# A gather stage's side work: dense halves spread to quad 78, W1 parts two per quad from quad 79

## The chip, the cores and the metric

The kernel runs on one core of one Trainium2 chip. The metric is the device time of one launch in microseconds, the median of three timed runs. One more execution was taken with the hardware profiler; all rows below come from it.

## What is computed

A graph layer on 6250 nodes with 256 features and 100000 edges that are sorted by destination:

```python
for layer in range(6):
    agg = segment_sum(h[src], dst, num_segments=n)
    z = (h + agg) @ W1[layer] + b1[layer]
    z = relu(batchnorm(z, g1[layer], be1[layer]))
    z = z @ W2[layer] + b2[layer]
    z = batchnorm(z, g2[layer], be2[layer])
    h = z if layer == 5 else relu(z)
x = x + h + mix(layernorm(x))      # linear attention over 8 heads, once
x = x + ffn(layernorm(x))          # 8 experts of three matmuls, weighted per node, once
```

The change lies in the sum over the edges and in the product with W1 of layers 1 to 5. The batch norm needs the statistics of all nodes, so a layer's second product starts only when all of W1's results are there.

## The kernel before

**The data.** The nodes' features stand transposed in Z, seven chunks of 896 columns. The edges are cut into 784 tiles of 128, seven units of 112 tiles. Of each unit 50 tiles are *gathered* and 62 tiles are *dense*.

**Gathered tiles.** GpSimd fetches 128 source rows a tile from the table y_table with one indirect DMA (L680). Four tiles make a quad. A unit has 13 quads, the last of only two tiles, so a later layer has 91 quads (n = 0 to 90) and 350 gathers. Four quads have a place at a time (RQ = 4): the gathers of quad n wait until TensorE has used up quad n - 4. A quad then goes through ScalarE (quad_high, L1179: a copy rounded to the matmul's type), VectorE (quad_low, L1448: the rest, rows minus rounded rows, into the place of the raw rows) and TensorE (quad, L839: one matmul a tile with a one-hot matrix that VectorE makes a quad ahead, L1457). Every three or four quads a group ends: VectorE sums its bank (group_rows, L1544), TensorE transposes it (group_columns, L847), VectorE adds it to Z (add_group, L1557).

**Dense tiles.** Layer 0 builds an adjacency matrix for them in 49 blocks, 7 chunks of sources times 7 units, which every later layer reads. SP loads a block, ScalarE casts it in two halves of four and three tiles (cast_half, L1192, three places), TensorE multiplies each half with the chunk's rows (dense_half, L934, 16 or 12 matmuls), and after the second half VectorE adds the block to Z (add_dense, L1571). Once a chunk the rows' rounded copy and its rest are made (high_terms; low_terms, L1441 on VectorE). So a later layer has 98 halves. PRE = 6 of them run ahead of quad 0; the other 92 are spread by halves_at over quads 0 to NDG - 1, one or two behind each quad. All engines follow the same order.

**W1.** Z times W1 is cut into 15 parts of mostly 448 columns (w1_part, L962: eight matmuls into two banks; even and odd parts take turns on two pairs of banks). Part 0 waits until all dense blocks are added; a part also waits for the groups that write its columns, and from part 2 on for the eviction of the last part in the same pair of banks. ScalarE evicts a part one quad later (evict_z1, L1201), VectorE takes its batch norm statistics two quads later (z1_stats, L1575). Before the change, part i runs behind quad W1G + i, so parts 0 to 13 behind quads 75 to 88; part 14 follows quad 90 and its group. Then come the batch norm's coefficients and W2 (L1003).

Each engine runs its instructions in the order in which the program issues them; semaphores tie the engines. VectorE's turn at quad n is: quad_low(n), the one-hots of n + 1, the group that ended at n - 1, the dense adds of the halves at n - 1, add_group of the group that ended at n - 2, z1_stats of n - 2.

Of the kernel before, what the change touches and what calls it, by code (L numbers as in the profile page):

```python
# [4 lines left out]
P = 128  # L5
# [3 lines left out]
def gps_layer(nc, N, E, x, src, dst, dst_next, base, gnn_w1, gnn_w2, gnn_par, mix_par, ffn_w, ffn_par, ffn_wr, ffn_br,  # L9
# [30 lines left out]
    NC = NT // CT  # L40
    YP = (CT + 1) // 2
    CN = CT * P
    HN = CN // 2
# [6 lines left out]
    S = NC  # L50
    ST = ET // S
    GJ = 4
    QS = [0, 3, 6, 9]
# [6 lines left out]
    G1, GD = -(-GS // GJ), -(-AT // GJ)  # L60
    N1 = S * G1
# [3 lines left out]
    BW, BWL = 24, 14  # L65
# [5 lines left out]
    HB = [(0, 17), (17, 33), (33, 49)]  # L71
# [10 lines left out]
    CA = 4  # L82
    NAC = 3
    NL = 3
    PRE, NDG, W1G, W2A = 6, 74, 75, 3
    LG = ET // EJ
    REAL = (E + P - 1) // P
    EPS_LN, EPS_BN, EPS_STD, EPS_FFN = 1e-5, 1e-5, 1e-5, 1e-3
    assert NC * CT == NT and S * ST == ET and TA + TB == CT and GS % PJ == 0 and ST % PJ == 0 and AT % BJ == 0
    assert PAD < HN and HN <= 512 and N - (NT - 1) * P > 0 and UW <= 512 and HB[-1][1] == NT  # L90
    assert all((b - a) * BW <= 512 for a, b in HB) and W1G > NDG and W1G + 2 * NC - 4 >= (S - 1) * G1 + QS[1] + 2
    assert W1G + 2 * NC - 2 < N1 and HN >= P

    TG = [q * GJ for q in QS] + [GS + q * GJ for q in QD]
    assert all(b - a <= 14 and a % PJ == 0 for a, b in zip(TG, TG[1:] + [ST]))
# [13 lines left out]
    with ctx:  # L109
# [225 lines left out]
        W1_PARTS = HALVES + 1  # L335
# [4 lines left out]
        def first_layer(l):  # L340
            return isinstance(l, int) and l == 0
# [107 lines left out]

        def w1_at(l, n):  # L450

            i = n - W1G
            return i if not first_layer(l) and 0 <= i < W1_PARTS - 1 else None

        def w1_rest(l):
            return range(0 if first_layer(l) else W1_PARTS - 1, W1_PARTS)
# [326 lines left out]
        def _(pe):  # L783
# [154 lines left out]
            def w1_part(l, i):  # L938
                x_, n0, n1, h = W1_ORDER[i]
                c = x_ // 2  # L940

                if first_layer(l):
                    if i == 0:
                        pe.wait_ge(s_add, NGR0)
                elif i == W1_PARTS - 1:
                    pe.wait_ge(s_add, groups_before(l) + NGR)
                elif i == W1_PARTS - 2:
                    pe.wait_ge(s_add, groups_before(l) + NGR - 1)
                elif x_ == HALVES - 1:
                    pe.wait_ge(s_add, groups_before(l) + (S - 1) * GPS)  # L950
                elif h == 0:
                    pe.wait_ge(s_add, groups_before(l) + (c + 1) * GPS + 1)
                if i == 0:
                    pe.wait_ge(s_dad, blocks_before(l + 1) * FB)
                    hold(pe, s_w1, (l + 1) * LANES)
                if i >= 2:

                    last = max(k for k in range(i) if W1_ORDER[k][3] == h)
                    pe.wait_ge(s_z1e, l * W1_PARTS + last + 1)
                for fo in range(FB):  # L960
                    for b in range(FB):
                        last = mm(z1_bank(h, fo)[:, 0:n1 - n0], W1[:, b, fo * P:(fo + 1) * P], Zt[:, b, n0:n1],  # L962
                                  start=(b == 0), stop=(b == FB - 1))
                    last.then_inc(s_z1, 1)

            def gather_stage(l):
                general_pass(l)
                for x_ in halves_before(l):
                    dense_half(l, x_)
                for n in range(quads(l)):  # L970
                    quad(l, n)
                    if first_layer(l) and n < N1:
                        for B in builds_at(n):
                            build_adjacency(B)
                    for x_ in halves_at(l, n):
                        dense_half(l, x_)
                    if ends_group(n - 1) is not None:
                        group_columns(l, ends_group(n - 1))
                    if first_layer(l) and set_at(n, MIX_LAG) is not None:
                        mix_products(set_at(n, MIX_LAG))  # L980
                    if w1_at(l, n) is not None:
                        w1_part(l, w1_at(l, n))
                group_columns(l, GROUP_OF[quads(l) - 1])
                for i in w1_rest(l):
                    w1_part(l, i)
                    if first_layer(l) and i == 1:
                        mix_totals()
# [146 lines left out]
        def _(act):  # L1134
# [130 lines left out]
            def gather_stage(l):  # L1265
                if first_layer(l):
                    clear_block(0)
                    for B in range(NBLD):
                        move_adjacency(B)
                        if B % BU == BU // 2 and B // BU + 1 < S:  # L1270
                            clear_block(B // BU + 1)
                        if B % BU == BU - 1:
                            store_block(B // BU)

                    act.wait_ge(s_dmm, NBLD * BC)
                    act.wait_ge(s_doh, DT * 2)
                def half(x_):
                    k = x_ // 2
                    cast_half(l, x_)
                    if x_ % 2 and k % units(l) == 1 and k // units(l) + 1 < NC:  # L1280
                        high_terms(l, k // units(l) + 1)
                high_terms(l, 0)
                if first_layer(l):
                    for n in range(N1, N0):
                        for x_ in halves_at(l, n):
                            half(x_)
                        if set_at(n, 1) is not None:
                            mixing(set_at(n, 1))
                else:
                    for x_ in halves_before(l):  # L1290
                        half(x_)
                    for n in range(N1):
                        quad_high(l, n)
                        for x_ in halves_at(l, n):
                            half(x_)
                        if n > 0 and w1_at(l, n - 1) is not None:
                            evict_z1(l, w1_at(l, n - 1))
                for i in w1_rest(l):
                    evict_z1(l, i)

# [91 lines left out]
        def _(dve):  # L1392
# [219 lines left out]
            def gather_stage(l):  # L1612
                dense = [0]

                def after_half(x_, groups):

                    if x_ % 2:
                        add_dense(l, x_ // 2, groups)
                        dense[0] += FB
                        if x_ // 2 % units(l) == 2 and x_ // 2 // units(l) + 1 < NC:  # L1620
                            low_terms(l, x_ // 2 // units(l) + 1)
                if not first_layer(l):
                    low_terms(l, 0)
                general_pass(l)
                for x_ in halves_before(l):
                    after_half(x_, 0)
                added = 0
                for n in range(quads(l)):

                    if first_layer(l) and n < N1:  # L1630
                        for B in builds_at(n):
                            build_one_hots(B)
                    elif not first_layer(l):
                        quad_low(l, n)
                    if n + 1 < quads(l):
                        one_hots(l, n + 1)
                    if ends_group(n - 1) is not None:
                        group_rows(l, ends_group(n - 1))
                    for x_ in halves_at(l, n - 1) if n > 0 else ():
                        after_half(x_, added)  # L1640
                    if ends_group(n - 2) is not None:
                        add_group(l, ends_group(n - 2), dense[0])
                        added += 1
                    if n > 1 and w1_at(l, n - 2) is not None:
                        z1_stats(l, w1_at(l, n - 2))
                    if first_layer(l):
                        if n == N1:
                            low_terms(l, 0)
                        if set_at(n, 0) == 0:
                            mix_ones()  # L1650
                        if set_at(n, 2) is not None:
                            mix_set(set_at(n, 2), True)
                        if set_at(n, 0) is not None:
                            mix_set(set_at(n, 0), False)
                g = GROUP_OF[quads(l) - 1]
                group_rows(l, g)
                for x_ in halves_at(l, quads(l) - 1):
                    after_half(x_, added)
                if g > added:
                    add_group(l, g - 1, dense[0])  # L1660
                add_group(l, g, dense[0])
                one_hots(l + 1, 0)
                if first_layer(l):
                    mix_sums()
                for i in w1_rest(l):
                    z1_stats(l, i)
                    if first_layer(l) and i == 1:
                        mix_matrix()
# [364 lines left out]
```

## Time and profile before

| | us |
|---|---|
| median of three timed runs | 4827.85 (4826.98 to 4829.82) |
| the profiled execution | 4829.06 |
| its span, first to last instruction | 4827.3 |
| TensorE matmul busy | 4440.5 (92%) |
| GpSimd busy | 3119.4 (65%) |
| VectorE busy | 3032.4 (63%) |
| ScalarE busy | 2667.1 (55%) |

A later layer takes about 560 us (W2 starts at 1455.82 in layer 1 and at 2015.16 in layer 2), 474 of them from the first to the last gather (layer 1). Busy shares are means over stages of quite different limits; times of rows count from the span's start.

### The profile page before, as it was taken

To read this page: it belongs to the slowest core of one execution; us is meant where nothing else is said; L and a number is where in the kernel's file an instruction comes from. 1 tells how busy PE (TensorE), PEld (TensorE's weight loads), DVE (VectorE), ACT (ScalarE), POOL (GpSimd) and SP (SyncE) were. 2 spreads that over 40 slices of the span, in tenths; PEclk is the share of its full clock that TensorE was granted. 3 is DMA by queue.
4 is the path that set the end of the run, shared out by engine and by line. 5 is a ranking of instruction groups with operands and counts; after the bars stand their busy time and mean duration, and the time that the engine had idled before them with its cause. 6 is when DMAs were issued, how large, how long until landed. Compare 5 with 4: busy or idle time off the path is not lost.

```text
span 4827.3 us, 68096 instructions
## 1 busy us (share of the span) xinstructions
PE 4440.5 (92%) x18799; PEld 3230.4 (67%) x18799; DVE 3032.4 (63%) x6892; ACT 2667.1 (55%) x3373; POOL 3119.4 (65%) x3405
## 2 busy tenths in 40 slices
PE   4899899899988999889998999889998899999999
PEld 3666688477755777467764777558784766666665
DVE  6788666456664666556665566646665566666666
ACT  5677533555646565465655556465554255555555
POOL 3777765077772777457772777727774068778786
PEclk6999999999998999999998999999999899999999
DMA  6444653155533554255542555335545100000000
GB/s 210 155 135 153 218 151 102 70 157 167 159 106 116 170 166 143 66 181 156 163 127 102 161 162 151 111 116 164 168 146 185 39 10 8 8 8 8 8 8 8
DMA packets 197145, 560.08 MB, mean 116 GB/s; under 512 B 44306, under 2 KB 63228, under 8 KB 196668
## 3 DMA queue, kind: packets, MB, share of 16 engines
q0 software_dynamic: 109728, 299.78, 21.4%
q1 hardware_dynamic: 79676, 227.39, 13.9%
q10 hardware_dynamic: 7392, 28.90, 1.5%
q8 instruction: 141, 2.31, 0.2%
q14 instruction: 208, 1.70, 0.1%
HBM read 481.66 MB, written 74.24 MB: 115 GB/s over the span
## 4 chain that ended last, share of the span: by engine, by line
PE 62%; POOL 13%; issue 11%; DVE 6%; DMA 4%; ACT 2%; POOLq 0%; DVEq 0%; ACTq 0%; SPq 0%
PE bank L934 23%; PE bank L1101 11%; POOL G L680 7%; PE bank L1110 6%; POOL BIG L680 6%; PE bank L1003 6%; PE bank L839 5%; PE bank L836 5%; DMA G<-y_table,idx 3%; PE bank L882 3%; PE bank L962 1%; DVE Gsp L1448 1%; DVE BIG L1435 1%; ACT Gsp L1179 1%; ACT Z L1153 1%
## 5 line engine op out<-in xcount | busy, mean ns | idle before, releaser
L680 POOL DMA_INDIRECT G<-y_table,idx x1416 | 1463.8, 1034 | 1004.8 <-DMA y_table<-BIG 500.8
L934 PE MATMUL bank<-Ac,Ych 128*128 128x512 f32 x7644 | 1841.0, 395 | 18.9 <-DVE Ych L1441 18.9
L934 PEld LDWEIGHTS bank<-Ac,Ych 128*128 128x128 f32 x7644 | 1455.6, 190 | 329.9 <-DVE Ych L1441 20.1
L680 POOL DMA_INDIRECT BIG<-y_table,idx x870 | 896.2, 1030 | 266.1 <-issue 255.9
L1192 ACT CAST Ac<-BIG 128x2048 fp32r<-128x2048 uint8 (+1 forms) x546 | 912.0, 1686 | 211.8 <-PE bank L934 205.3
L839 PE MATMUL bank<-Gsp,onehot 128*128 128x512 f32 x1750 | 506.3, 410 | 145.6 <-DVE Gsp L1448 145.1
L1571 DVE TENSOR_TENSOR Z<-Z,bank 128x512 f32 x546 | 375.1, 687 | 417.4 <-PE bank L934 375.2
L1457 DVE TENSOR_SCALAR onehot<-iota,rel 128x128 fp32r<-128x128 f32 x2290 | 545.0, 305 | 84.9 <-PE bank L839 53.9
L1938 DVE TENSOR_TENSOR G<-G,bank 128x448 f32<-128x448 f32 x784 | 461.5, 618 | 215.6 <-ACT G L1356 114.1
L839 PEld LDWEIGHTS bank<-Gsp,onehot 128*128 128x128 f32 x1750 | 316.3, 191 | 269.2 <-issue 216.2
L1179 ACT CAST Gsp<-G 128x1024 fp32r<-128x1024 f32 (+1 forms) x230 | 232.6, 1011 | 474.7 <-DMA G<-y_table,idx 474.2
L1361 ACT ACTIVATE G<-G,fsh,fsc 128x448 f32<-128x448 f32 x448 | 334.0, 757 | 250.4 <-DVE G L1938 245.1
L1179 ACT CAST Gsp<-BIG 128x1024 fp32r<-128x1024 f32 (+1 forms) x225 | 229.7, 1021 | 397.3 <-DMA BIG<-y_table,idx 397.1
L1448 DVE TENSOR_TENSOR Gsp<-G,Gsp 128x1024 fp32r<-128x1024 f32 (+1 forms) x230 | 270.7, 1177 | 279.7 <-ACT Gsp L1179 279.7
L1448 DVE TENSOR_TENSOR Gsp<-BIG,Gsp 128x1024 fp32r<-128x1024 f32 (+1 forms) x225 | 267.1, 1187 | 173.4 <-ACT Gsp L1179 172.8
L1257 ACT CAST BIG<-bank 128x384 f32 (+2 forms) x672 | 279.9, 512 | 145.8 <-PE bank L882 137.3
L1110 PE MATMUL bank<-BIG,G 128*128 128x256 f32 x1568 | 347.7, 379 | 2.3 <-ACT G L1361 2.3
L1110 PEld LDWEIGHTS bank<-BIG,G 128*128 128x128 f32 x1568 | 297.8, 190 | 61.1 <-issue 20.4
L1575 DVE BATCH_NORM_STATS2 bst<-Z 128x6 f32<-128x448 f32 (+1 forms) x324 | 183.3, 607 | 200.7 <-ACT Z L1217 179.9
L836 PE MATMUL bank<-G,onehot 128*128 128x256 f32 x1072 | 266.1, 392 | 30.8 <-DMA G<-y_table,idx 30.8
L1003 PE MATMUL bank<-Z,W 128*128 128x448 f32 x672 | 269.6, 565 | 26.8 <-ACT Z L1153 26.8
L882 PE MATMUL bank<-BIG 128*128 128x408 bf16 (+1 forms) x1302 | 262.1, 332 | 21.1 <-ACT BIG L1257 10.8
(222 smaller groups left out, 5330.2 us busy)
## 6 DMA issues: line engine op xcount, KB each, us to landing
BIG<-adjacency SPq DMA_DIRECT2D x273, 448.0 KB, 3.6
BIG<-y_table SPq DMA_DIRECT2D x27, 896.0 KB, 6.0
G<-y_table,idx POOLq DMA_INDIRECT x1416, 2.8
y_table<-BIG SPq DMA_DIRECT2D x25, 896.0 KB, 3.9
adjacency<-BIG ACTq DMA_DIRECT2D x7, 3136.0 KB
BIG<-y_table,idx POOLq DMA_INDIRECT x870
BIG<-in_x SPq DMA_DIRECT2D x14, 896.0 KB, 7.5
y_table<-BIG ACTq DMA_DIRECT2D x7, 896.0 KB, 3.6
```

The source lines that it names most:

```text
L680: nc.gpsimd.indirect_dma_start(out=rows[:, j, :], out_offset=None, in_=y_table, in_offset=bass.IndirectOffsetOnAxis(ap=idx[:, t:t + 1], ax ...
L836: last = mm(group_bank(g)[:, 0:D], onehot[:, q, j, :].bitcast(fp32), rows[:, j, :], start=start, stop=stop)
L839: last = mm(group_bank(g)[:, 0:2 * D], onehot[:, q, j, :], Gsp[n % RQ][:, j, :, :].rearrange("p k f -> p (k f)"), start=start, stop=stop)
L934: last = mm(bank[2 * (k % 2) + b][:, 0:UW], Ych[pos % 2][:, i, s, b * P:(b + 1) * P], Ac[x_ % NAC][:, i - CA * h, :], start=(i == 0 and s ...
L1003: last = mm(bank[2 * h + fo][:, 0:HN], W2[:, b, fo * P:(fo + 1) * P], Zt[:, b, n0:n1], start=(b == 0), stop=(b == FB - 1))
L1101: mm(product_bank(e, second, name)[:, 0:HN], w, x_, start=True, stop=True).then_inc(s_fh, 1)
L1110: last = mm(out_bank(e, k)[:, 0:D], h2T[:, b, k * P:(k + 1) * P], We[:, 2, e, b, :], start=(b == 0), stop=(b == FB - 1))
L1179: nc.scalar.copy(Gsp[n % RQ][:, 0:tiles(n), 0, :], rows[:, 0:tiles(n), :]).then_inc(s_gh, 1)
L1192: nc.scalar.copy(Ac[x_ % NAC][:, 0:t1 - t0, :], Land[k % NL][:, t0:t1, :]).then_inc(s_ac, 1)
L1448: tt(Gsp[n % RQ][:, 0:m, 1, :], gathered(l, n)[0][:, 0:m, :], Gsp[n % RQ][:, 0:m, 0, :].bitcast(fp32), ALU.subtract).then_inc(s_gl, 1)
L1457: last = tsc(onehot[:, n % 2, j, :], iota[:, :], rel[:, t + j:t + j + 1], None, ALU.is_equal)
L1938: tt(to, a, product_bank(e, second, product_)[:, 0:HN], ALU.add).then_inc(s_fv, 1)
```

## The change

The 92 halves are spread over quads 0 to 77 rather than 0 to 73. W1's parts 0 to 12 run behind quads 79 to 85, two at a time (part 12 alone), rather than behind quads 75 to 87; part 13 stays behind quad 88, part 14 at the end. Evictions and statistics keep their distance of one and two quads. Layer 0 is as it was.

```diff
-    PRE, NDG, W1G, W2A = 6, 74, 75, 3
+    PRE, NDG, W1G, W2A = 6, 78, 79, 3
...
         def w1_at(l, n):
-            i = n - W1G
-            return i if not first_layer(l) and 0 <= i < W1_PARTS - 1 else None
+            if first_layer(l):
+                return range(0)
+            if n == N1 - 3:
+                return range(W1_PARTS - 2, W1_PARTS - 1)
+            return range(max(2 * (n - W1G), 0), min(max(2 * (n - W1G + 1), 0), W1_PARTS - 2))
...
-                    if w1_at(l, n) is not None:
-                        w1_part(l, w1_at(l, n))
+                    for i in w1_at(l, n):
+                        w1_part(l, i)
...
-                        if n > 0 and w1_at(l, n - 1) is not None:
-                            evict_z1(l, w1_at(l, n - 1))
+                        for i in w1_at(l, n - 1):
+                            evict_z1(l, i)
...
-                    if n > 1 and w1_at(l, n - 2) is not None:
-                        z1_stats(l, w1_at(l, n - 2))
+                    for i in w1_at(l, n - 2):
+                        z1_stats(l, i)
```

## Rows read from the trace of the kernel before

**Rows 1.** The page: busy us of each engine (share); the first group.
```profile
PE 4440.5 (92%) x18799; PEld 3230.4 (67%) x18799; DVE 3032.4 (63%) x6892; ACT 2667.1 (55%) x3373; POOL 3119.4 (65%) x3405
...
L680 POOL DMA_INDIRECT G<-y_table,idx x1416 | 1463.8, 1034 | 1004.8 <-DMA y_table<-BIG 500.8 <-issue 419.0 <-PE bank L836 42.7
```

**Rows 2.** Chain of waits, 1335 to 1460 us (layer 1), shares by line.
```profile
by line: issue 29.4%; POOL G L680 20.1%; POOL BIG L680 18.9%; PE bank L934 7.3%; DMA G<-y_table,idx 4.8%; PE bank L839 3.9%; PE bank L1003 3.9%; DVE Gsp L1448 2.5%; PE bank L962 2.4%; ACT Gsp L1179 1.7%; DVE bmv L1675 0.9%; ACT Z L1153 0.6%
```

**Rows 3.** GpSimd's waits, 993 to 1442 us: us in total, times, longest.
```profile
POOL G L680 <- PE bank L839: 7.9, 6, 6.4
POOL BIG L680 <- PE bank L839: 1.5, 5, 0.3
```

**Rows 4.** Busy (count) by window, quads 4 to 73 of layers 1 to 5.
```profile
993.58:1360.02 366.44, 354.13 (x1569) 289.30 (x1568) 230.04 (x483) 215.91 (x161) 284.19 (x270) 1.00 0.53 160
...
sum 1842.84, PE 1786.23 PEld 1457.83 DVE 1148.24 ACT 1082.62 POOL 1429.86; mean PE 357.25 PEld 291.57 DVE 229.65 ACT 216.52 POOL 285.97
```

**Rows 5.** The same for quads 74 to 78 (18 gathers), five layers.
```profile
sum 117.19, PE 100.20 PEld 70.17 DVE 68.12 ACT 44.29 POOL 89.76; mean PE 20.04 PEld 14.04 DVE 13.62 ACT 8.86 POOL 17.95
```

**Rows 6.** The same for quads 79 to 90 (46 gathers), five layers.
```profile
sum 289.31, PE 251.81 PEld 131.09 DVE 189.13 ACT 118.59 POOL 220.62; mean PE 50.36 PEld 26.22 DVE 37.83 ACT 23.72 POOL 44.12
```

**Rows 7.** GpSimd's timeline, layer 1: start, us, instruction [idle before <-releaser].
```profile
1373.78 1.35 POOL L680 DMA_INDIRECT G<-y_table,idx  x1 [0.30 <-issue]
...
1382.01 0.95 POOL L680 DMA_INDIRECT BIG<-y_table,idx  x1 [0.30 <-issue]
...
1385.75 0.95 POOL L680 DMA_INDIRECT BIG<-y_table,idx  x1 [0.30 <-issue]
```

**Rows 8.** VectorE's timeline, the same stretch.
```profile
1373.10 1.22 DVE L1448 TENSOR_TENSOR Gsp<-BIG,Gsp 128x1024 fp32r<-128x1024 f32 x1
1374.23 0.95 DVE L1457 TENSOR_SCALAR onehot<-iota,rel 128x128 fp32r<-128x128 f32 x4
...
1385.84 1.23 DVE L1448 TENSOR_TENSOR Gsp<-BIG,Gsp 128x1024 fp32r<-128x1024 f32 x1 [3.11 <-ACT Gsp L1179]
...
1388.37 1.14 DVE L1575 BATCH_NORM_STATS2 bst<-Z 128x6 f32<-128x448 f32 x2
```

**Rows 9.** L1441 (low_terms) by window, quads 4 to 73, five a layer.
```profile
sum 1842.84, DVE 50.53; mean DVE 10.11
```

**Rows 10.** TensorE's timeline, quads 73 to 75 and 78 of layer 1.
```profile
1364.98 6.53 PE L934 MATMUL bank<-Ac,Ych 128*128 128x512 f32 x28
1371.35 1.07 PE L839 MATMUL bank<-Gsp,onehot 128*128 128x512 f32 x4
...
1374.46 1.17 PE L839 MATMUL bank<-Gsp,onehot 128*128 128x512 f32 x4 [1.81 <-DVE Gsp L1448]
...
1387.21 1.16 PE L839 MATMUL bank<-Gsp,onehot 128*128 128x512 f32 x4 [0.22 <-DVE Gsp L1448]
1388.50 0.44 PE L847 MATMUL bank<-ident,G 128*128 128x128 f32 x2
1388.78 3.17 PE L962 MATMUL bank<-Z,W 128*128 128x448 f32 x8
```

**Rows 11.** Chain of waits, layer 0's end: ten W1 parts in a row.
```profile
852.12 30.19 PE bank L962 x80
```

**Rows 12.** ScalarE's timeline, layer 1: a part's evictions; quad 90's cast.
```profile
1378.67 0.97 ACT L1201 COPY Z<-bank 128x448 f32<-128x448 f32 x2 [0.71 <-PE bank L962]
...
1443.25 0.62 ACT L1179 CAST Gsp<-BIG 128x512 fp32r<-128x512 f32 x1 [0.88 <-DMA BIG<-y_table,idx]
```

**Rows 13.** VectorE's timeline at quad 90 of layer 1.
```profile
1443.39 1.10 DVE L1575 BATCH_NORM_STATS2 bst<-Z 128x6 f32<-128x426 f32 x2
1444.41 0.67 DVE L1448 TENSOR_TENSOR Gsp<-BIG,Gsp 128x512 fp32r<-128x512 f32 x1
```

**Rows 14.** By window, last gather to W2, layers 1 and 2 (PEclk after POOL).
```profile
1441.47:1455.82 14.35, 6.02 (x16) 3.89 (x16) 8.63 (x24) 3.27 (x9) 0.00 (x0) 0.59 0.11 30
2002.74:2015.16 12.42, 3.86 (x16) 2.44 (x16) 8.63 (x24) 3.25 (x9) 0.00 (x0) 0.96 0.13 35
```

More of the change, by code:

```diff
@@ L90, in gps_layer @@
     assert PAD < HN and HN <= 512 and N - (NT - 1) * P > 0 and UW <= 512 and HB[-1][1] == NT
-    assert all((b - a) * BW <= 512 for a, b in HB) and W1G > NDG and W1G + 2 * NC - 4 >= (S - 1) * G1 + QS[1] + 2
-    assert W1G + 2 * NC - 2 < N1 and HN >= P
+    assert all((b - a) * BW <= 512 for a, b in HB) and W1G > NDG and W1G + NC - 2 >= (S - 1) * G1 + QS[1] + 2
+    assert W1G + NC < N1 - 3 and HN >= P
     TG = [q * GJ for q in QS] + [GS + q * GJ for q in QD]
```

## Prediction, made before the changed kernel was run

> **What bounds the kernel now.** I read the page first. TensorE is busy 92% of the span, GpSimd 65%, and the page's first group is the gather on GpSimd [rows 1]. Those shares are averages, so next I took the stage that the change touches, the gather stage of a later layer, and asked the chain of waits over its end (layer 1, last quads and first W2 products). More than two thirds of that chain are gathers and the "issue" time between them (20.1 + 18.9 + 29.4%), the dense matmuls have 7.3% and the W1 products 2.4% [rows 2]. GpSimd's waits in the whole stage say the same: TensorE held it up for 7.9 + 1.5 us, 6.4 of which is one wait at the stage's start, while TensorE works off the six halves ahead of quad 0 [rows 3]; the other ten are about 0.3 each, the issue time that stands before every gather anyhow. That start is left as it is: halves_at gives one half to each of quads 0 to 3 in both versions. So from quad 4 to quad 90 GpSimd runs without a stop and sets the stage: 0.95 + 0.30 = 1.25 us for a gather, 5.0 for a quad of four.
>
> Nothing that TensorE does faster shows in the time by itself, then. But the gathers are not all 0.95 us. In quads 4 to 73 the 270 gathers take 285.97 us a layer against 270 x 0.947 = 255.7, a stretch of 30.3 us; in quads 74 to 78 it is 17.95 - 18 x 0.947 = 0.9, in quads 79 to 90 44.12 - 46 x 0.947 = 0.6 [rows 4 to 6]. The timeline shows where it comes from. The gather that starts at 1373.78 takes 1.35 us; it starts inside quad_low's subtraction (1373.10, 1.22 us). The gather at 1385.75 takes 0.95, and there the subtraction starts 0.09 us after it [rows 7, 8]. In the last quads each quad_low follows its own gathers at a fixed distance and starts just behind a gather's start, so nothing is hit. A quad that TensorE, ScalarE or VectorE hold up falls at any phase. Five low_terms of 2.02 us (50.53 us in 25) in the dense stretch can hit too [rows 9]; if a gather starts halfway into each, that is 5 us. The other 25 us over 70 quads are 0.36 us a quad.
>
> TensorE is nearly full in that stretch: busy 357.25 of 368.57 us, idle 11.3 [rows 4]. It is late for most quads, and lateness is what costs stretch.
>
> **The change part by part.** No instruction is added or dropped: 98 halves and 15 W1 parts a layer as before. The moved steps issue no DMA. SP's block loads wait for casts and follow the halves, at most four quads later, and the next layer's loads wait for stages behind this one.
>
> (a) *Dense halves over 78 quads instead of 74.* A pair of halves is 28 matmuls in 6.37 us (1364.98 to 1371.35) and a quad 0.92 [rows 10]. The 92 halves are 3.96 us a quad before and 3.75 after. The work taken out of the stretch up to quad 78 is the four W1 parts of quads 75 to 78. Ten parts take 30.19 us in layer 0, 3.02 each [rows 11], so 12.1 us of TensorE's time a layer. If TensorE set the end, the layer would be 12.1 shorter; if quad_low's phase has nothing to do with lateness, 0. Between them: a quad with one half takes 0.92 + 3.18 = 4.1 us against 5.0 of gathers, so a quad that is on time idles 0.9 and saves its 0.36 of stretch. The 12.1 us are used up by the idle time and by the shorter stage: 12.1 / (0.9 + 0.36) = 9.6 more quads on time, 9.6 x 0.36 = 3.5 us. I take -3.5 a layer.
>
> Here the Trainium skill has a rule. The rows show the subtraction at 1.22 and 1.23 us whether it starts before or behind a gather, and the gather 0.4 longer when it starts second [rows 7, 8]. "SBUF — State Buffer", section "SBUF: two separate sides", says that a VectorE operation with two SBUF inputs and a GpSimd one take the shared port pair as a lock, and the one that comes second blocks until the other ends. Half of that agrees with the rows. By the rule an untimely subtraction costs on average half its length, 0.61; the gain would be 12.1 / 1.51 x 0.61 = 4.9, the cost in (b) about 0.7 more, and the sum 4 us lower in all.
>
> (b) *W1 parts two a quad from quad 79.* Set T to the end of quad 78's last gather (1382.01 + 0.95); quad 78 is on TensorE 4.25 us later, at 1387.21 [rows 7, 10]. The dense work now ends with one half at quad 76 and two at quad 77, which has only two tiles. Quad 76 is on time at T - 3.25. Quad 77 follows 4.1 later (T + 0.85, arrival T - 0.75), quad 78 after 0.46 + 6.37 (T + 7.7, arrival T + 4.25). Quad 79 follows 3.1 later, as quad 75 follows quad 74 now (1371.35 to 1374.46, held by quad_low behind the last add_dense): T + 10.8. From there a quad is 0.92 + 2 x 3.02 = 6.96, and 0.28 more at the two group ends (1388.50 to 1388.78, after which W1 goes on) [rows 10]. Quad 85 starts at T + 10.8 + 6 x 6.96 + 0.56 = T + 53.1 and is done at T + 54.2.
>
> Behind it waits the ring of four: the gathers of quad 89 wait for quad 85. Now they start at T + 10 x 5.0 + 0.3, with 0.6 of stretch T + 50.9. So 3.4 us are lost a layer, all at the end where nothing covers them. The same six late quads also stretch gathers (6 x 0.36 = 2.2), but ahead of that wait, which swallows it; what comes behind it I put at 0.4. Together +3.8. Bounds: +3.0 if quad 79 is on time, +5.5 if the stretch is 0.7 a quad and tops the wait. The part 13 at quad 88, quads 89 and 90 and the last W1 part stay in place; by then TensorE has caught up (T + 59.4 at quad 88).
>
> Is something else slower than 6.96? VectorE has a subtraction 1.23, one-hots 0.95 and four bn_stats 2.3, 4.5 together, and a group's sums in one quad of three; ScalarE two pairs of evictions, 1.94, and a cast of at most twice the half one's 0.62, 3.2 together [rows 8, 12]. Neither. A part's eviction is due two parts later, so 0.97 lies beside a part of 3.02.
>
> (c) *The end.* VectorE runs the two bn_stats of part 12 (1443.39, 1.10 us) ahead of quad 90's subtraction at 1444.41, while its cast ended at 1443.87 [rows 12, 13]. Part 12 now runs at quad 85 and that delay goes: -0.5 a layer; at least 0, at most 0.54.
>
> Sum: -3.5 + 3.8 - 0.5 = -0.2 a layer, -1 over five layers. The profiled execution took 4829.06 us (span 4827.3 and 1.8 around it), 1.2 above the median of 4827.85. 4829.06 - 1 is 4828; beside the median it is 4827, which I predict: no change. (About 0.2%, 9.7 us, is what this kernel's measurement can tell from none.)
>
> **Rivals.**
> *More quads fall into step.* If on-time quads use less idle time than 0.9, the same 12.1 us free more of them. For: at 30 us there is far more stretch to win than 3.5. Against: a pair of halves (6.37 + 0.92) always makes the next quad late by over 2 us, and there are still 14 of them. With 8 won in (a): -4.7 x 5 = -24, 4803. It decides from 5.5 on.
> *The ring wait isn't paid back.* Slower: stretch depends on the casts and the add_dense around quad_low, not on how full TensorE is, so (a) gives 0 and quad 89's gathers wait 3.8 us: +3.3 x 5 = +16, 4844. For: in quads 4 to 73 the stretch is there although TensorE still idles 11.3. Against: in quads 74 to 78, half relieved, it is down to 0.2 a quad [rows 5]. It decides when (a) gives under 1.4.
> *ScalarE's order becomes the bound in the tail.* A pair's evictions stand between two casts; should each quad take 1 us more than 6.96, the wait grows by 6: +30, 4857. The busy sums speak against it.
> *The clock at the layer's end.* From the last gather to W2 layer 1 takes 14.35 us at a granted clock of 0.59, layer 2 12.42 at 0.96 [rows 14]: part of it at 1.2 rather than 2.4 GHz, after quads with waits of 1 to 2 us between them. Three of the five layers are of the slow kind. All five would be +4 (4831), none -6 (4821). "TensorE: Matmul & The Clock Gate", section "HAM oscillation — how this bites in real kernels", says that waiting between bursts brings the half clock back; by that rule quads 89 and 90, which stand alone as before, would bring it in either kernel.
>
> **How the numbers follow.** No change 0.44 (it takes in the clock). More quads in step 0.28, ring wait not paid back 0.20, ScalarE's order 0.04; 0.04 for a gain that I see no place for. So faster 0.32, same 0.44, slower 0.24. The likeliest alone spans 4818 to 4837. For 8 in 10 the range goes to 4808 (most of the faster rival) and to 4844 (the ring wait unpaid).
>
> **What would show it.** Right: W1 parts in pairs, about 7 us between quads 80 and 85; a GpSimd wait for TensorE of about 2 us ahead of quad 88's and 89's gathers, which is not there now; stretch over quads 4 to 78 down from 31 to about 28 us a layer, and TensorE idle up there by 8; quad 90's subtraction straight behind its cast. Wrong: gathers that never wait at the end, so the pairs are cheaper than worked out; a stretch unchanged, or halved; an end at the half clock in all five layers.

## The result and the profile after

The changed kernel is slower: 4857.48 us (median of 8 runs, 4852.85 to 4867.17) against 4827.41 for the kernel before beside it (8 runs, 4824.07 to 4834.02). The ratio is 1.0063 with an interval of 1.0052 to 1.0074, 30 us. The profiled execution took 4852.9 us, 23.8 more than the one of before. Lines after the edit are three higher than before (the gather is L683); the rows of a run below have that run's own line numbers, up to three higher.

The page shows as many instructions on each engine as before [rows 1], and busy times that hardly moved:

```profile
span 4851.2 us, 68096 instructions
...
PE 4446.7 (92%) x18799; PEld 3245.6 (67%) x18799; DVE 3032.3 (63%) x6892; ACT 2660.8 (55%) x3373; POOL 3123.5 (64%) x3405
```

So the difference is in waits and in stretch. The windows of the changed kernel, cut as in [rows 4 to 6, 14], say where: quads 4 to 73, 74 to 78, 79 to 90, the last gather to W2, and last a stretch of layer 1's end (PEclk stands after POOL).

```profile
sum 1823.11, PE 1719.29 PEld 1391.99 DVE 1117.87 ACT 1038.17 POOL 1411.11; mean PE 343.86 PEld 278.40 DVE 223.57 ACT 207.63 POOL 282.22
...
sum 118.05, PE 115.35 PEld 94.82 DVE 78.39 ACT 79.57 POOL 90.62; mean PE 23.07 PEld 18.96 DVE 15.68 ACT 15.91 POOL 18.12
...
sum 318.34, PE 292.58 PEld 172.24 DVE 202.52 ACT 123.22 POOL 247.28; mean PE 58.52 PEld 34.45 DVE 40.50 ACT 24.64 POOL 49.46
...
1445.49:1462.19 16.70, 10.13 (x29) 7.34 (x27) 7.98 (x24) 2.91 (x8) 0.00 (x0) 0.70 0.07 25
2010.45:2029.86 19.41, 10.76 (x28) 7.88 (x28) 10.25 (x29) 2.90 (x8) 0.00 (x0) 0.59 0.07 23
...
sum 84.56, PE 45.47 PEld 32.88 DVE 46.72 ACT 14.54 POOL 0.00; mean PE 9.09 PEld 6.58 DVE 9.34 ACT 2.91 POOL 0.00
...
1446.60:1452.00 5.40, 4.95 (x13) 3.55 (x11) 1.27 (x4) 1.17 (x3) 0.00 (x0) 0.60 0.02 8
```

A fifth of each sum is a layer's mean. Quads 4 to 78 went from (1842.84 + 117.19) / 5 = 392.0 to 388.2 us, quads 79 to 90 from 57.9 to 63.7, the end from 13.6 to 16.9. That is -3.8 + 5.8 + 3.4 = +5.4 a layer, 27 over five.

The same row takes the gathers' time apart. The 46 gathers of quads 79 to 90 need 46 x (0.947 + 0.30) = 57.4 us. GpSimd's busy time above 46 x 0.947 = 43.6 is stretch; what is then left of the window is waiting. Before: stretch 0.6, waiting 0. After: stretch 49.5 - 43.6 = 5.9, and waiting 63.7 - 49.5 - 13.8 = 0.4. The same sum for the 288 gathers of quads 4 to 78 gives a stretch of 31.2 before and 27.6 after.

The chain of waits of layer 1, 1335 to 1465 us (as [rows 2]), has turned over: the gathers' 20 + 19% have become 3%, TensorE's products three quarters.

```profile
by line: PE bank L965 35.2%; PE bank L937 25.7%; PE bank L842 12.1%; issue 5.1%; DMA BIG<-y_table,idx 4.0%; DVE Gsp L1451 3.3%; PE bank L1006 2.6%; ACT Gsp L1182 1.9%; POOL BIG L683 1.8%; POOL G L683 1.3%; ACT Z L1204 1.2%; PE bank L850 1.0
```

Yet GpSimd's waits from 1000 to 1446 us (as [rows 3], without the stage's start) name TensorE with nothing but the 0.3 us that stand before every gather (in layers 2, 4 and 5 one wait, ahead of quad 89, has 1.1):

```profile
POOL BIG L683 <- PE bank L842: 4.3, 14, 0.3
POOL G L683 <- PE bank L842: 2.1, 7, 0.3
```

Four timelines of layer 1's end show the rest: TensorE (quads 85 to 90 are the L842 rows, the L965 row at 1446.65 is part 13), ScalarE, VectorE and GpSimd. Columns are start, us, instruction, and in brackets the idle time before it and who ended it.

```profile
1433.03 1.43 PE L842 MATMUL bank<-Gsp,onehot 128*128 128x512 f32 x4
1434.69 3.25 PE L965 MATMUL bank<-Z,W 128*128 128x448 f32 x8 [0.23 <-ACT Z L1204]
1437.42 1.43 PE L842 MATMUL bank<-Gsp,onehot 128*128 128x512 f32 x4
1441.29 1.17 PE L842 MATMUL bank<-Gsp,onehot 128*128 128x512 f32 x4 [2.43 <-DVE Gsp L1451]
...
1444.81 2.04 PE L842 MATMUL bank<-Gsp,onehot 128*128 128x512 f32 x4 [1.79 <-DVE Gsp L1451]
1446.65 3.62 PE L965 MATMUL bank<-Z,W 128*128 128x256 f32 x8
1449.70 1.85 PE L842 MATMUL bank<-Gsp,onehot 128*128 128x512 f32 x4
1452.34 0.70 PE L842 MATMUL bank<-Gsp,onehot 128*128 128x512 f32 x2 [0.79 <-DVE Gsp L1451]
```

```profile
1433.58 0.97 ACT L1204 COPY Z<-bank 128x448 f32<-128x448 f32 x2 [2.04 <-PE bank L965]
1434.43 1.06 ACT L1182 CAST Gsp<-BIG 128x1024 fp32r<-128x1024 f32 x1
1437.97 0.97 ACT L1204 COPY Z<-bank 128x448 f32<-128x448 f32 x2 [2.48 <-PE bank L965]
1438.82 1.06 ACT L1182 CAST Gsp<-BIG 128x1024 fp32r<-128x1024 f32 x1
1439.77 1.06 ACT L1182 CAST Gsp<-G 128x1024 fp32r<-128x1024 f32 x1
...
1450.30 0.65 ACT L1204 COPY Z<-bank 128x256 f32<-128x256 f32 x2 [5.41 <-PE bank L965]
1450.83 0.63 ACT L1182 CAST Gsp<-BIG 128x512 fp32r<-128x512 f32 x1
```

```profile
1428.36 1.23 DVE L1451 TENSOR_TENSOR Gsp<-G,Gsp 128x1024 fp32r<-128x1024 f32 x1 [2.21 <-ACT Gsp L1182]
...
1435.52 1.23 DVE L1451 TENSOR_TENSOR Gsp<-BIG,Gsp 128x1024 fp32r<-128x1024 f32 x1 [2.70 <-ACT Gsp L1182]
...
1439.91 1.22 DVE L1451 TENSOR_TENSOR Gsp<-BIG,Gsp 128x1024 fp32r<-128x1024 f32 x1 [0.27 <-ACT Gsp L1182]
...
1443.46 1.20 DVE L1451 TENSOR_TENSOR Gsp<-G,Gsp 128x1024 fp32r<-128x1024 f32 x1
...
1451.50 0.69 DVE L1451 TENSOR_TENSOR Gsp<-BIG,Gsp 128x512 fp32r<-128x512 f32 x1 [4.13 <-ACT Gsp L1182]
```

```profile
1428.79 1.62 POOL L683 DMA_INDIRECT BIG<-y_table,idx  x1 [0.30 <-issue]
...
1435.71 1.85 POOL L683 DMA_INDIRECT G<-y_table,idx  x1 [0.30 <-issue]
...
1440.37 1.59 POOL L683 DMA_INDIRECT G<-y_table,idx  x1 [0.30 <-issue]
...
1443.51 1.96 POOL L683 DMA_INDIRECT BIG<-y_table,idx  x1 [0.30 <-issue]
```

Read down in time. Behind the last pair the cast of quad 86 (1434.43) stands on ScalarE behind a part's eviction, that of quad 87 (1438.82) behind part 12's. Their subtractions follow at 1435.52 and 1439.91, and that of quad 88 at 1443.46; TensorE waits 2.43 and 1.79 us for the last two. Each of these subtractions has just begun when a gather starts, and that gather takes 1.6 to 2.0 us instead of 0.95. Quad 88 comes to TensorE at 1444.81, beside the last gathers, and part 13 behind it. Behind those two waits the granted clock is 0.60 (1446.60 to 1452.00, more at 1.2 than at 2.4 GHz), and part 13 takes 3.62 us (1.99 in the kernel before). Its eviction stands ahead of quad 90's cast on ScalarE: the cast starts at 1450.83, 5.4 us after the gathers' end (1.8 before). On TensorE part 13 stands ahead of quads 89 and 90. In the kernel before it was done before the gathers ended at 1441.47:

```profile
1439.30 1.99 PE L962 MATMUL bank<-Z,W 128*128 128x256 f32 x8
1443.23 1.21 PE L839 MATMUL bank<-Gsp,onehot 128*128 128x512 f32 x4 [1.94 <-DVE Gsp L1448]
1445.23 1.19 PE L839 MATMUL bank<-Gsp,onehot 128*128 128x512 f32 x2 [0.79 <-DVE Gsp L1448]
```

In this layer TensorE waits 0.79 us for quad 90's subtraction in either kernel. In the changed one it no longer waits for quad 89's: part 13 fills that time and more.

### The profile page after: what moved, and what is told of

It is laid out like the page before. It is cut to its first block, busy times and chain, and to the rows that moved or that the text cites. A ratio compares the mean times of both kernels' runs of the same rounds, so it can differ in the third digit from the quotient of the medians.

```text
span 4851.2 us, 68096 instructions
## 1 busy us (share of the span) xinstructions
PE 4446.7 (92%) x18799; PEld 3245.6 (67%) x18799; DVE 3032.3 (63%) x6892; ACT 2660.8 (55%) x3373; POOL 3123.5 (64%) x3405
## 4 chain that ended last, share of the span: by engine, by line
PE 66%; POOL 10%; issue 9%; DVE 6%; DMA 5%; ACT 3%; DVEq 0%; POOLq 0%; ACTq 0%; SPq 0%
PE bank L937 22%; PE bank L1104 11%; PE bank L1113 6%; PE bank L1006 6%; PE bank L965 5%; PE bank L842 5%; POOL G L683 5%; PE bank L839 4%; POOL BIG L683 4%; DMA G<-y_table,idx 3%; PE bank L885 3%; DVE Gsp L1451 2%; DMA BIG<-y_table,idx 1%; DVE BIG L1438 1%; ACT Gsp L1182 1%
## 5 line engine op out<-in xcount | busy, mean ns | idle before, releaser
L683 POOL DMA_INDIRECT G<-y_table,idx x1416 | 1447.0, 1022 | 1022.2 <-DMA y_table<-BIG 514.6
L683 POOL DMA_INDIRECT BIG<-y_table,idx x870 | 917.7, 1055 | 265.0 <-issue 242.8
L842 PE MATMUL bank<-Gsp,onehot 128*128 128x512 f32 x1750 | 521.9, 420 | 165.6 <-DVE Gsp L1451 164.9
L842 PEld LDWEIGHTS bank<-Gsp,onehot 128*128 128x128 f32 x1750 | 321.8, 194 | 273.2 <-issue 219.9
```

The lines of the kernel that those rows point to most:

```text
L683: nc.gpsimd.indirect_dma_start(out=rows[:, j, :], out_offset=None, in_=y_table, in_offset=bass.IndirectOffsetOnAxis(ap=idx[:, t:t + 1], ax ...
L842: last = mm(group_bank(g)[:, 0:2 * D], onehot[:, q, j, :], Gsp[n % RQ][:, j, :, :].rearrange("p k f -> p (k f)"), start=start, stop=stop)
```

## The experiments

The theory: the pairs make the quads from 79 on late; a late quad is paid in stretch or in the wait for the ring of four, and at the end through the order on ScalarE. The rivals: the dense halves of quads 74 to 77 do the harm; part 13's place alone does it; the half clock does it. From x4 on most kernels also cut the subtraction that stretches the gathers. Of each kernel's stage these are the means a layer, in us, worked out from the windows of its profiled execution as above; each ratio is against the kernel before on the same chip:

| kernel | quads 4 to 78 (stretch) | quads 79 to 90 (stretch, waiting) | end | median | ratio to before |
|---|---|---|---|---|---|
| before | 392.0 (31.2) | 57.9 (0.6, 0) | 13.6 | 4827.41 | |
| after | 388.2 (27.6) | 63.7 (5.9, 0.4) | 16.9 | 4857.48 | 1.0063 [1.0052, 1.0074] |
| x1 | 393.1 (32.1) | 63.8 (3.8, 2.6) | 16.8 | 4871.28 | 1.0073 [1.0056, 1.0089] |
| x2 | 391.2 (30.5) | 63.7 (3.6, 2.7) | 14.0 | 4856.60 | 1.0048 [1.0031, 1.0064] |
| x3 | 388.4 (27.8) | 64.3 (6.6, 0.3) | 14.3 | 4853.89 | 1.0041 [1.0028, 1.0054] |
| x4 | 377.2 (16.7) | 59.0 (1.7, 0) | 14.1 | 4770.86 | 0.9870 [0.9852, 0.9888] |
| x5 | 378.7 (17.8) | 63.2 (0.6, 5.3) | 19.1 | 4819.32 | 0.9971 [0.9960, 0.9981] |
| x6 | 379.2 (18.2) | 61.8 (4.5, 0) | 14.7 | 4793.35 | 0.9917 [0.9895, 0.9939] |
| x7 | 389.2 (28.5) | 62.8 (5.5, 0) | 14.3 | 4840.30 | 1.0017 [1.0004, 1.0029] |
| x8 | 374.3 (13.6) | 62.0 (4.7, 0) | 14.0 | 4773.46 | 0.9874 [0.9851, 0.9897] |
| x9 | 374.9 (14.1) | 58.8 (1.5, 0) | 13.8 | 4755.91 | 0.9854 [0.9837, 0.9871] |
| x10 | 373.5 (13.0) | 59.3 (2.0, 0) | 14.1 | 4752.49 | 0.9844 [0.9829, 0.9860] |
| x11 | 384.8 (23.5) | 57.7 (0.4, 0) | 14.3 | 4792.10 | 0.9926 [0.9912, 0.9940] |

**x1, the pairs alone.** The changed kernel with the dense halves back on quads 0 to 73. W1's parts stay where the change has them, written as a table.

```diff
-    PRE, NDG, W1G, W2A = 6, 78, 79, 3
+    PRE, NDG, W1G, W2A = 6, 74, 79, 3
...
+        W1_AT = {79: [0, 1], 80: [2, 3], 81: [4, 5], 82: [6, 7], 83: [8, 9], 84: [10, 11], 85: [12], 88: [13]}
...
```

> The dense halves end at quad 73 as before; the W1 parts run in pairs behind quads 79 to 85 and part 13 behind quad 88, as after. Theory (the backlog of the pairs is worked off too slowly before the layer's end): pairs alone bring the whole loss and miss the dense gain of 3.8 us a layer; gathers of quads 79 to 90 about 63 us a layer (before 57.8, after 63.6), from the last gather to W2 about 16.5 (13.6, 16.9), so +8 a layer and about 4867. Rival (the two halves behind the short quad 77 make quad 79 late, and that is the loss): quad 79 is on time here, the end is 14 or less and the time 4827 to 4840.

Measured 1.0073. The windows of quads 4 to 78 and 79 to 90:

```profile
sum 1965.52, PE 1867.90 PEld 1515.46 DVE 1213.34 ACT 1122.42 POOL 1524.08; mean PE 373.58 PEld 303.09 DVE 242.67 ACT 224.48 POOL 304.82
...
sum 319.02, PE 271.86 PEld 150.28 DVE 185.68 ACT 121.51 POOL 237.00; mean PE 54.37 PEld 30.06 DVE 37.13 ACT 24.30 POOL 47.40
```

The last twelve quads and the end cost what they cost after the whole change; quads 4 to 78 give nothing back. So the pairs are the loss, and the spread halves do no harm: the first rival falls. By the windows the spread halves gain 4 to 5 us a layer. The timed runs don't resolve that: the two intervals overlap.

**x2, the pairs early.** Halves to quad 73, pairs behind quads 75 to 79, none behind 80 to 82, single parts behind 83 to 85 and 88. The schedule is a table here too, as in x3, x6, x7, x8 and x10.

```diff
-    PRE, NDG, W1G, W2A = 6, 78, 79, 3
+    PRE, NDG, W1G, W2A = 6, 74, 79, 3
...
+        W1_AT = {75: [0, 1], 76: [2, 3], 77: [4, 5], 78: [6, 7], 79: [8, 9],
+                 83: [10], 84: [11], 85: [12], 88: [13]}
         def w1_at(l, n):
...
+            return () if first_layer(l) else W1_AT.get(n, ())
```

> The dense halves end at quad 73; parts 0 to 9 in pairs behind quads 75 to 79, 10 to 13 singly behind quads 83, 84, 85 and 88. Theory: the same five pairs, but the backlog of about 9 us is gone by quad 83; the end is 13 to 13.6 us as before and quad 90's cast follows its landing by 1.8 us; what is left is stretch of the gathers, 0.7 us for each late quad, 3 to 5 a layer: 4840 to 4850. Rival (pairs in themselves, their four bn_stats and evictions, spoil the end): the end stays near 16.9 and the time near 4857.

Measured 1.0048, slower than expected. The end is cured (quad 88 is on TensorE 3.2 us before the last gather ends), with part 13 in the same place. But quads 79 to 90 are as long as with the late pairs: stretch 47.19 - 43.56 = 3.6 and, by the same sum, waits of 2.7.

```profile
sum 318.64, PE 255.57 PEld 144.64 DVE 204.77 ACT 114.05 POOL 235.97; mean PE 51.11 PEld 28.93 DVE 40.95 ACT 22.81 POOL 47.19
...
sum 69.96, PE 35.94 PEld 24.66 DVE 38.62 ACT 16.49 POOL 0.00; mean PE 7.19 PEld 4.93 DVE 7.72 ACT 3.30 POOL 0.00
```

The lateness outlives the pairs that made it: quad 85, six quads behind the last pair, still comes 5.8 us later than before. No window of this study in which pairs run ahead of quad 85 without a cut of the subtraction stays under 62 us.

**x3, part 13 at the end.** The changed kernel, with part 13 ahead of part 14 rather than behind quad 88.

```diff
+        W1_AT = {79: [0, 1], 80: [2, 3], 81: [4, 5], 82: [6, 7], 83: [8, 9], 84: [10, 11], 85: [12]}
...
         def w1_rest(l):
-            return range(0 if first_layer(l) else W1_PARTS - 1, W1_PARTS)
+            return range(0 if first_layer(l) else 13, W1_PARTS)
```

> As after, but part 13 follows quad 90 and its group, ahead of part 14. Theory (quad 90's cast waits behind the eviction of the late part 13): the cast follows the gathers' end by 2 us rather than 6.3, and part 13's own 1.8 to 3 us come behind quad 90 instead; the end is 15 to 16 us rather than 16.9 and the time 4848 to 4855. Rival (the half clock at the end is the cost, whatever the order): the end is 17 or longer, and the time 4857 or more.

Measured 1.0041, in the range given. ScalarE's timeline at layer 1's end (the gathers end at 1447.51):

```profile
1449.33 0.62 ACT L1180 CAST Gsp<-BIG 128x512 fp32r<-128x512 f32 x1 [2.47 <-DMA BIG<-y_table,idx]
1454.51 0.65 ACT L1202 COPY Z<-bank 128x256 f32<-128x256 f32 x2 [4.57 <-PE bank L963]
```

Quad 90's cast waits for its own gather again and starts 1.82 us behind it; the eviction comes later. The end falls from 16.9 to 14.3, although part 13 itself now lies in it. So part 13's place is shown as the cause of most of the longer end. That is 2.6 of the 9.2 us which the change loses a layer behind quad 78, so the second rival falls too. x3 moves the part on TensorE and its eviction on ScalarE at once, so the run doesn't tell the two orders apart. The rows of the changed kernel do in part: TensorE waits 0.79 to 1.15 us in the five layers for quad 90's subtraction, and more than that ScalarE's order can't have cost directly. The third rival falls as the main cause: the low clock is there in x3 too (0.56 from 1443.20 to 1449.00), and its end is short.

**x4, the subtraction cut by tiles, in the kernel before.** One VectorE instruction a tile instead of one a quad.

```diff
-                m = tiles(n)
-                tt(Gsp[n % RQ][:, 0:m, 1, :], gathered(l, n)[0][:, 0:m, :], Gsp[n % RQ][:, 0:m, 0, :].bitcast(fp32),
-                   ALU.subtract).then_inc(s_gl, 1)
+                for a in range(0, tiles(n), 1):
+                    b = min(a + 1, tiles(n))
+                    last = tt(Gsp[n % RQ][:, a:b, 1, :], gathered(l, n)[0][:, a:b, :],
+                              Gsp[n % RQ][:, a:b, 0, :].bitcast(fp32), ALU.subtract)
+                last.then_inc(s_gl, 1)
```

> The kernel before with quad_low cut into one subtraction a tile (four of a quarter of the columns). Theory (a gather that starts inside a subtraction waits until that one ends): a gather waits at most about 0.4 us, so of the 25 us of stretch a layer some 7 are left; TensorE, which idles only 11 us in quads 4 to 73, then sets the pace, so 8 to 11 us a layer are won: 4770 to 4790. Rival (the lock is handed on from one subtraction to the next, or the stretch has another cause): stretch stays above 25 us a layer and the time at 4827 or a little more, for VectorE's extra instructions.

Measured 0.9870: 61 us faster, by an edit that gives VectorE more instructions. The window of quads 4 to 78:

```profile
sum 1886.24, PE 1862.32 PEld 1520.60 DVE 1274.29 ACT 1126.13 POOL 1446.96; mean PE 372.46 PEld 304.12 DVE 254.86 ACT 225.23 POOL 289.39
```

The window is 14.8 us shorter a layer, and 14.5 of it is the stretch that went (31.2 to 16.7): stretch, and not TensorE, set its length. More stretch is left than the 7 us of the forecast; five gathers a layer that low_terms hold are 5.1 of it.

**x5, the same cut in the changed kernel.** The diff is that of x4.

> The changed kernel with quad_low cut into one subtraction a tile. Theory (the pairs' backlog costs the end whatever the stretch is): quad 85 still starts 53 us after quad 78's last gather, quad 89's gathers wait for it by 2 to 3 us, the end is near 17 us; against this, TensorE no longer has W1 parts in quads 75 to 78 and was the bound of the cut kernel, so quads 4 to 78 take about 368 us rather than 377: 4750 to 4765. Rival (the end is late only because stretched gathers and late quads feed each other): with little stretch the end is 14 us and the gathers of quads 79 to 90 take 59, so 4725 to 4740.

Measured 0.9971, 48 us slower than x4: the forecast missed by 54 us or more. GpSimd's waits from quad 79 to 90 of layer 1, and the windows of quads 79 to 90 and of the end:

```profile
POOL G L683 <- PE bank L842: 5.0, 3, 2.4
POOL BIG L683 <- PE bank L842: 2.3, 3, 1.7
```

```profile
sum 316.10, PE 291.07 PEld 172.61 DVE 205.44 ACT 121.36 POOL 220.83; mean PE 58.21 PEld 34.52 DVE 41.09 ACT 24.27 POOL 44.17
...
sum 95.63, PE 54.60 PEld 38.50 DVE 57.16 ACT 16.17 POOL 0.00; mean PE 10.92 PEld 7.70 DVE 11.43 ACT 3.23 POOL 0.00
```

Here the ring wait of my prediction stands in the open: 1.7, 2.2 and 2.4 us ahead of quads 87, 88 and 89. Without stretch it is 5.3 a layer, with stretch 0.4, and the window is 63.2 or 63.7: the one swallows the other. The gain of the spread halves is gone as well (378.7 against x4's 377.2), which fits a gain in stretch alone.

**x6, a smoother order, with the cut.** One or two parts a quad, quads 79 to 88.

```diff
+        W1_AT = {79: [0, 1], 80: [2, 3], 81: [4], 82: [5, 6], 83: [7], 84: [8], 85: [9, 10],
+                 86: [11], 87: [12], 88: [13]}
```

> Dense halves to quad 78, quad_low cut, and W1's parts spread so that the backlog is used up by quad 88 (pairs behind quads 79, 80, 82 and 85, single parts behind 81, 83, 84, 86, 87, part 13 behind 88). Theory: quads 4 to 78 about 368 us as with the cut alone plus the spreading, gathers of quads 79 to 90 59 to 60, end 14: about 4728. Rival (two parts a quad cost as such): the end is 16 or more, about 4745 or more.

Measured 0.9917, far from the forecast. The end is cured (14.7), the ring wait is gone, quads 79 to 90 still take 61.8 us with a stretch of 4.5, and quads 4 to 78 gain nothing over x4. In these last quads the cut often doesn't help: over the five layers 33 gathers start in one of the first two pieces, and 19 of them are held to the end of the fourth, 3.7 of the 4.5 us a layer. One of them (VectorE's four pieces, GpSimd's gather):

```profile
1418.48 1.41 DVE L1450 TENSOR_TENSOR Gsp<-G,Gsp 128x256 fp32r<-128x256 f32 x4
1418.69 2.01 POOL L681 DMA_INDIRECT BIG<-y_table,idx  x1 [0.30 <-issue]
```

In x4, over quads 4 to 90, it is 9 of 183. Why the hold passes from piece to piece in x6 stays open.

**x7, the smoother order without the cut.**

> The same spread of W1's parts without the cut. Theory: dense stretch 3.8 us shorter a layer than before, as after; late quads from 79 to 88 still stretch the gathers by 2 to 4; end 13 to 14 as before: 4820 to 4835. Rival (the dense halves behind quads 74 to 77 make the loss): near 4850.

Measured 1.0017, above the forecast. The windows of quads 79 to 90 and of the end:

```profile
sum 313.89, PE 303.14 PEld 179.87 DVE 205.48 ACT 122.18 POOL 245.17; mean PE 60.63 PEld 35.97 DVE 41.10 ACT 24.44 POOL 49.03
...
sum 71.59, PE 29.92 PEld 19.13 DVE 43.19 ACT 16.44 POOL 0.00; mean PE 5.98 PEld 3.83 DVE 8.64 ACT 3.29 POOL 0.00
```

No wait, an end of 14.3, and still a stretch of 5.5. TensorE is busy 60.6 of 62.8 us. In the kernel before it had 57.9 - 50.4 = 7.5 us free in these quads, and four parts more need 12. In both layouts, this one and that of the change, they make the quads late.

**x8, x6 with low_terms cut by tiles too.**

```diff
-                tt(Ych[pos % 2][:, :, 1, :], Rb[row_buffer(pos)], Ych[pos % 2][:, :, 0, :].bitcast(fp32),
-                   ALU.subtract).then_inc(s_sl, 1)
+                for t in range(CT):
+                    last = tt(Ych[pos % 2][:, t, 1, :], Rb[row_buffer(pos)][:, t, :],
+                              Ych[pos % 2][:, t, 0, :].bitcast(fp32), ALU.subtract)
+                last.then_inc(s_sl, 1)
```

> As the smooth spread with the cut, and low_terms too is cut into one subtraction a tile. Theory: of the five low_terms' 5 us of stretch a layer 4 go; where GpSimd sets the pace of quads 4 to 78 that is 2 to 4 us a layer: 4710 to 4725. Rival (TensorE sets the pace, so nothing is gained): as without it, 4728.

Measured 0.9874. The total missed as x6's did; against x6 it is 20 us less, and quads 4 to 78 are 4.9 us a layer shorter, the 5 us that the prediction put down to low_terms.

**x9, the kernel before with both cuts; x10, both cuts and a mild form of the change** (halves to quad 75, parts 0 to 13 behind quads 77 to 88, two behind 80 and 83); **x11, the kernel before with the subtraction in two pieces.**

```diff
-    PRE, NDG, W1G, W2A = 6, 78, 79, 3
+    PRE, NDG, W1G, W2A = 6, 76, 79, 3
...
+        W1_AT = {77: [0], 78: [1], 79: [2], 80: [3, 4], 81: [5], 82: [6], 83: [7, 8], 84: [9],
+                 85: [10], 86: [11], 87: [12], 88: [13]}
```

That is x10's order; x9 has the cuts of x4 and x8 alone. x11 has x4's with a step of two tiles:

```diff
+                for a in range(0, tiles(n), 2):
+                    b = min(a + 2, tiles(n))
```

> The kernel before (dense to quad 73, one W1 part a quad) with quad_low and low_terms both cut into one subtraction a tile. Theory (GpSimd sets the pace also with the cut, TensorE only just keeps up): the five low_terms give back up to 5 us a layer in quads 4 to 78, so 372 to 374 us there and 4750 to 4760. Rival (TensorE is the bound once quad_low is cut): quads 4 to 78 stay at 377 and the time at 4771, and GpSimd waits for quads that TensorE has not used up.

> Both cut, dense halves to quad 75, W1 one part a quad from quad 77 with two pairs (behind quads 80 and 83), part 13 behind 88. Theory (what a pair delays is made good within two quads, so neither ring nor end suffers, and TensorE has a little more room in the dense quads): quads 4 to 78 at 372 to 374, gathers of quads 79 to 90 59 to 60.5, end 14: 4750 to 4765, within 10 us of the kernel without the spreading. Rival (every quad that is late stretches gathers, pair or not): gathers of quads 79 to 90 at 62 and 4770 or more.

> The kernel before with quad_low cut in two (two tiles each). Theory (a gather waits for the rest of the one subtraction it started in): a hit costs at most 0.55 instead of 1.1, so the stretch of quads 4 to 78 lies between the uncut 31.5 and the four-way 16.8 us a layer, near 21 to 24, and the time at 4785 to 4805. Rival (only the number of instructions counts, not their length): like the uncut one, 4827 or more.

Measured 0.9854, 0.9844 and 0.9926, all three where they were expected. Quads 4 to 78 of x11, x9 and x10, in this order:

```profile
sum 1924.08, PE 1876.92 PEld 1524.85 DVE 1233.27 ACT 1127.34 POOL 1481.03; mean PE 375.38 PEld 304.97 DVE 246.65 ACT 225.47 POOL 296.21
```

```profile
sum 1874.50, PE 1854.26 PEld 1518.65 DVE 1284.74 ACT 1130.07 POOL 1434.36; mean PE 370.85 PEld 303.73 DVE 256.95 ACT 226.01 POOL 286.87
```

```profile
sum 1867.44, PE 1837.53 PEld 1505.17 DVE 1276.10 ACT 1121.66 POOL 1428.78; mean PE 367.51 PEld 301.03 DVE 255.22 ACT 224.33 POOL 285.76
```

The dose answers: whole, in two, by tiles, by tiles and low_terms too gives a stretch of 31.2, 23.5, 16.7, 14.1 us a layer. x9 and x10 are the fastest kernels here, 1.5% below the kernel before; their intervals overlap, so the mild order adds nothing that can be told.

## Why the prediction was wrong

**The bound: right. (a): right in size, by luck in part.** -3.5 a layer was forecast for the spread halves, -3.8 measured; TensorE's idle time in quads 4 to 73 rose from 11.3 to 364.6 - 343.9 = 20.8 (+9.5, forecast 8), and the stretch fell from 31.2 to 27.6 (forecast 31 to 28). All of this is read from one profiled execution of each kernel; x3 and x7, with the spread too, have 388.4 and 389.2, x1 without it shows no gain in its windows, nor does x5 against x4, where half of the stretch is gone. The step between is not what the rows show. I had 9.6 more quads on time and unhit, each saving its 0.36. The subtractions hold nearly as many gathers in quads 4 to 78 as before, 45 a layer for 47, but each for less, 0.46 us for 0.53.

**The pace of the pairs in (b): right.** Quad 79 reaches TensorE at T + 11.1 (forecast 10.8), quad 85 at T + 52.9 (53.1), means of five layers.

**What that costs in (b): mis-sized, +5.8 for +3.8.** Quad 89's gathers start at T + 55.3 rather than 50.9, 4.3 later where I had 3.4. The ring alone has them there: where it holds a gather (as in x5), the gather starts 2.2 us behind the start of its quad on TensorE, and I had allowed 1.2; 52.9 + 2.2 = 55.1. Little of that shows as waiting, because the stretch ahead of it, 4.4 us where I put six times 0.36, has used up the time. Behind that point I allowed 0.4 of stretch, and the mean is 1.5. 0.36 was an average over quads that are hit and quads that are not, a poor price for quads that are all late. In quads 79 to 90 47 gathers are held over the five layers, 0.63 us each. The prediction's estimate of 0.61 a hit, half a subtraction, which it drew from the Trainium skill's rule of the lock ("SBUF — State Buffer", section "SBUF: two separate sides"), was the nearer price; the trace agrees with it here.

**"By then TensorE has caught up (T + 59.4 at quad 88)": this step failed.** Quad 88 reaches TensorE at T + 64.6. Quad 86 still comes as forecast, 4.4 behind quad 85: part 12 lies between them, and T + 59.4 has that in it. But I let quads 87 and 88 follow at TensorE's own 0.92 us, and they come at 3.9 and 3.5. In layer 1 quad 87's cast (1438.82) stands behind part 12's eviction, which waits for TensorE, and VectorE goes without a gap from quad 87's subtraction over one-hots, a group's sum and statistics to quad 88's; once W1 runs out, the chain through three engines sets the pace. So part 13 and its eviction slid between the gathers' end and quad 90.

**(c): wrong sign, +3.4 for -0.5,** which follows from that step. The statistics of part 12 did leave quad 90's path, but part 13 came into it, on TensorE ahead of quad 89 and by its eviction ahead of quad 90's cast. x3 shows it by moving the part, x2 and x7 by making quad 88 earlier.

**The rivals.** The ring wait came, but (a) paid, so it was not the rival of 4844. ScalarE's order was the nearest in kind, and its 4857 was the time measured, by coincidence: it was to lengthen each pair beyond 6.96 us, and the pairs kept their pace. It acted behind them, on quad 87's cast, and as one link among others. The clock: after the change the end has .70 .59 .86 .80 .80 in the five layers, before .59 .96 .58 .97 .60: a mean of 0.75 against 0.74, with an end 3.4 us longer. But the low clock (1.2 GHz) comes earlier, around TensorE's waits for quads 87 and 88, and takes in part 13: 3.62, 3.61, 2.65, 3.08 and 3.00 us in the five layers, where each had 1.99 before. That is 1.2 us on the mean, and so a share of the 3.4 that I had not seen; in x2 part 13 takes 3.5 to 3.6 us too, starts 1.4 ahead of the gathers' end, and the end is 14.0: the low clock costs the end much only where part 13 is late as well.

What stays open: windows and timed runs don't agree to the microsecond. x1's windows give 51 us, its profiled execution took 4883.73 (+55), its median is +39. For the changed kernel they are 27, 24 and 30. So the size of (a) rests on the profile alone.

## What to carry to other kernels

When work is moved into the last steps of a pipeline, first compare it with the idle time of the engine that must do it there (12 us into 7.5 us), and then let the pipeline run out at the pace of its slowest chain of engines, not of the engine that was late. A wait and a contention that fall on the same instructions hide one another: taking one away shows the other at its full size. If a long operation of one engine stretches many short ones of another, cut it into pieces before moving work around it: here that gave 1.3 to 1.5%, the moving nothing that can be told.

## What the hardware showed that I had not expected

A gather that starts inside a subtraction is held for what remains of it: 1.04, 0.76 and 1.15 us remain at 1435.71, 1440.37 and 1443.51, and the gathers take 0.90, 0.64 and 1.01 more than 0.95, that is 0.12 to 0.14 less than what remains. A gather can be held too when it starts just ahead: at quad 4 of layer 1, before the change, one starts at 993.59, the subtraction at 993.62, and the gather takes 2.07 us. The subtraction keeps its 1.20 to 1.23 us in every row. The same section of the Trainium skill ("SBUF — State Buffer", section "SBUF: two separate sides") has whichever starts second block; the traces show it for the gather, and no run here for the subtraction. With the cut, the hold mostly ends with the piece; x6 has the exceptions. In x4, a subtraction of four pieces (VectorE) and the gather that starts inside it (GpSimd):

```profile
1182.17 1.43 DVE L1449 TENSOR_TENSOR Gsp<-BIG,Gsp 128x256 fp32r<-128x256 f32 x4
```

```profile
1182.64 1.11 POOL L680 DMA_INDIRECT G<-y_table,idx  x1 [0.30 <-issue]
```

The gather takes 1.11 us, although 0.96 us of the four pieces still lie ahead. In the changed kernel, where the subtraction is whole, the gather at 1440.37 had 0.76 ahead of it and took 1.59. And the hits repeat. In the paired quads the subtractions come about 7 us apart (1428.36 and 1435.52), and the gathers that they hit are five of 1.25 us and one stretch of about 0.67 apart (1428.79 and 1435.71), 6.92 us: the next subtraction falls on the start of a gather again.
